# Expert rows by an inverted table: scatters into a sorted copy are replaced by one-hot products and gathers

## The chip, the cores and the metric

The kernel runs on one core of a Trainium2 chip. The metric is device time in microseconds, here 2294.48 us as the median of three runs (2291.92 to 2296.41). One more execution was taken with the profiler; it took 2297.31 us.

## The reference

A batch of 8 sequences of 512 rows and width 256 goes through a cross-attention layer and then through a mixture of experts. What matters here is the second part:

```python
def _L0_ffn_ref(x, shared_up, shared_down, routed_up, routed_down, router_w):
    H, F, E_SHARED, E_ROUTED, K = (256, 1024, 1, 8, 2)
    shared_out = shared_out + _expert(x, shared_up[i], shared_down[i])
    probs = jax.nn.softmax(jnp.einsum('bsh,he->bse', x, router_w), axis=-1)
    top_k_prob, top_k_idx = jax.lax.top_k(probs, K)
    onehot = jax.nn.one_hot(top_k_idx, E_ROUTED, dtype=x.dtype)
    gates = jnp.einsum('bsk,bske->bse', top_k_prob, onehot)
    for e in range(E_ROUTED):
        routed_out = routed_out + gates[..., e:e + 1] * _expert(x, routed_up[e], routed_down[e])
    return shared_out + routed_out + x
```

`_expert` is an up-product (256 to 1024), a GELU and a down-product (1024 to 256). Every row passes the shared expert and two of eight routed ones, so 4096 rows give 8192 entries.

## The kernel before

Attention runs for the first 1590 us or so. Behind it each engine walks through the same list of expert tiles (`tiles`, L1370). First come six tiles of the shared expert, one per batch of 512 rows (batches 0 to 5), then 27 routed tiles, 12 of 512 rows and 15 of 256, each with one expert's weights, and then two late shared tiles (batches 6 and 7). A tile has eight steps (four when it is half): step f does an up-product of 128 hidden columns (`up_product`, L1631, six matmuls of 512 columns), ScalarE takes the GELU twice (`hidden`, L1717 and L1718: once whole, once rounded), the difference of the two is taken (L1788 on VectorE; for the first 15 steps L1564 on GpSimd), and a down-product (`down_product`, L1654, twelve matmuls of 256 columns) adds to the output. TensorE's order is fixed by the program: in step f it issues `up_product(t, f)` and then `down_product(t, f-2)`; the first two up-products of the next tile stand between the last two down-products of this one. Batch 0 also carries the last of attention and the router's logits.

Routing is computed on VectorE between the shared sum of batch 0 and the difference of step 15 (L1811 to L1856): the two best experts of every row, ranks by a product with a triangle of ones (`rank_rows`, L1617), and for each entry its place in an order sorted by expert (`idx`). Behind `idx` GpSimd runs eight batches of scatters (L1572 to L1591): for each batch and each of its four columns of 128 rows and each of two experts an indirect DMA writes the rows, with four more numbers each (token and experts), to `sorted_rows`, which was filled with zeros during attention (L587). When all 64 scatters have landed (`s_scatall`), the sync engine's queue loads the rows of the first two routed tiles; further tiles are loaded in `refill` two tiles ahead. TensorE turns the rows (`transpose_rows`, L1668). For the first routed tile this stands in batch 5 behind step f=3. The results of a tile go back by indirect DMAs on GpSimd (`give_back`, L1600), to addresses that VectorE works out per tile from the four extra numbers (`address`, L1929). In batch 2 VectorE also works out, in `tables`, which expert each tile has and where its rows start. GpSimd, TensorE, VectorE and ScalarE each work strictly in their program's order; semaphores join them.

Of the kernel before, what the change touches and what calls it, by code (L numbers as in the profile page):

```python
# [12 lines left out]
I32 = mybir.dt.int32  # L13
# [5 lines left out]
ZERO = 325  # L19
# [6 lines left out]
class Shapes:  # L26


    def __init__(self, x, ctx, cos, Wq, routed_up):
        self.B, self.N, self.D = x.shape  # L30
        self.S = ctx.shape[1]
        self.HD = 2 * cos.shape[1]
        self.INNER = Wq.shape[1]
        self.PAIRS = self.INNER // P
        self.KD = self.D // P
        self.QT = self.N // P
        self.KT = self.S // P
# [9 lines left out]
        self.DW = self.D + 4  # L47
        assert 2 * self.HD == P and self.KD == 2 and self.N == 512 and self.KT == 8 and self.PAIRS == 8


def prepare(nc, sh, x, ctx_in, cos, sin, lat_g, lat_b, ctx_g, ctx_b, Wq, Wkv, Wo, wpack, keep):
# [3 lines left out]
    with ExitStack() as es:  # L55
# [73 lines left out]
        def _(pool):  # L129
# [5 lines left out]
                               pattern=[[-1, P]], channel_multiplier=1).then_inc(s_cc, 1)  # L135
            pool.wait_ge(s_cc, 2)
            pool.memset(keep["zero"][:], 0.0).then_inc(s_const, 1)
# [112 lines left out]
def attention(nc, sh, es, mem, x, ctx_in, bo, router_w, wpack, ctxT, latT, start, xn_d, xnT, xs, den_d, rden_d, keep):  # L250
# [172 lines left out]
    s_zero = sem("s_zero")  # L423
# [141 lines left out]
    def gpsimd(pool):  # L565
        flat = xs.rearrange("r d -> (r d)").rearrange("(c p z) -> c p z", p=P, z=ZERO)
        PARTS = flat.shape[0] // B
        assert PARTS * B == flat.shape[0] and PARTS <= PAIRS
# [16 lines left out]
        def slot(b, p):  # L585
            if p < PARTS:
                pool.dma_start(flat[b * PARTS + p], keep["zero"][:]).then_inc(s_zero, 16)  # L587
# [11 lines left out]
        def zeroed():  # L599
            pool.wait_ge(s_zero, 16 * flat.shape[0])  # L600

        return dict(last_rstd=last_rstd, zeroed=zeroed)
# [605 lines left out]
def expert_tables(sh, sb):  # L1208
    QT, NT, ROUTED = sh.QT, sh.B * sh.QT, sh.BIG + sh.SMALL
    return (sb("spare", [P, QT]), sb("aside", [P, QT]), sb("whither", [P, QT]), [sb(f"dest{i}", [P, QT], I32) for i in range(2)],  # L1210
            sb("e_less", [P, sh.E]), sb("meta", [P, NT, sh.DW - sh.D]), [sb(f"gate{i}", [P, NT]) for i in range(2)],
            [sb(f"idx{i}", [P, NT], I32) for i in range(2)], sb("tile_u", [P, ROUTED]), sb("tile_e", [P, ROUTED]),
            sb("tile_ei", [P, ROUTED], I32), sb("tile_at", [P, ROUTED], I32))


def experts(nc, sh, es, mem, att, start, xn_d, xnT, xs, ys, shared_up, shared_down, routed_up, routed_down, out, ident, logits, tables):
# [7 lines left out]
    U, UNITS, BIG, SMALL, DW = sh.U, sh.UNITS, sh.BIG, sh.SMALL, sh.DW  # L1224
# [5 lines left out]
    LIFT = 64  # L1230
# [6 lines left out]
    spare, aside, whither, dest, e_less, meta, gate, idx, tile_u, tile_e, tile_ei, tile_at = tables  # L1237
# [26 lines left out]
    rows = over(AT["q_all"], ("rows0", [P, QT, DW]), ("rows1", [P, QT, DW]))  # L1264
    pair = over(AT["sums"], ("pair0", [P, 2 * QT * DW])) + over(AT["x_all"], ("pair1", [P, 2 * QT * DW]))
# [6 lines left out]
    acc = [t[:] for t in (acc0, acc1, acc2, acc3, acc4, acc5)] + [t[:, :, 0:D] for t in rows]  # L1272
# [3 lines left out]
    def routing(shape, n=0):  # L1276
# [5 lines left out]
        if len(shape) == 1:  # L1282
# [5 lines left out]
    stage = [t[:] for t in rows] + [t[:, h * QT * DW:(h + 1) * QT * DW].rearrange("p (t d) -> p t d", d=DW)  # L1288
                                    for t in pair for h in range(2)]
    STAGES = len(stage)  # L1290
# [3 lines left out]
    probs = routing([NT, E])  # L1294
    mx, tot, rtot = routing([NT], 1), routing([NT], 1), routing([NT], 1)
    below, tmp = routing([NT, E]), routing([NT, E])
    sel = [routing([NT, E]) for n in range(2)]
    best = [routing([NT], 1) for n in range(2)]
    both = routing([NT, E])
# [3 lines left out]
    posf = routing([NT], 1)  # L1303
    count, base = routing([E], 1), routing([E], 1)
    units, twos = routing([E], 1), routing([E], 1)
    u_end, t_end, s_end = routing([E], 1), routing([E], 1), routing([E], 1)
    u_at, t_at, s_at = routing([E], 1), routing([E], 1), routing([E], 1)
    taken, rest = routing([E], 1), routing([E], 1)
    big_a, small_a = routing([E], 1), routing([E], 1)
    hit, hit2 = routing([ROUTED, E], 1), routing([ROUTED, E], 1)  # L1310
    many = routing([E, KU], 1)
# [4 lines left out]
    rank_ps = [bank[:, 0:NT * E] for bank in proj]  # L1316

# [5 lines left out]
    s_idx, s_table = sem("f_idx"), sem("f_table")  # L1323
    s_stage = [sem(f"f_stage{i}") for i in range(STAGES)]
    s_again = [sem(f"f_again{i}") for i in range(B - STAGES)]
    s_scat = [sem(f"f_scat{i}") for i in range(STAGES)]
    s_meta = sem("f_meta")
    s_scatall = sem("f_scatall")
# [10 lines left out]
    s_addr, s_dest = sem("f_addr"), sem("f_dest")  # L1339
    s_back, s_free = sem("f_back"), sem("f_free")  # L1340
# [93 lines left out]
    def sync(sp, finish):  # L1434
# [5 lines left out]
        def row_of(r, half):  # L1440
            return sp.value_load(tile_at[0:1, bass.ds(r, 1)], min_val=0, max_val=(UNITS if half else UNITS - 2) * U)

        def load_rows(at, i, half):
            n = QT // 2 if half else QT
            sp.dma_start(rows[i][:, 0:n], xs[bass.ds(at, n * P)].rearrange("(p t) d -> p t d", p=P)).then_inc(s_rows[i], 16)

# [6 lines left out]
        for b in range(HEAD - 2):  # L1453
            sp.wait_ge(s_up, FT * (b + 1))
            load_part(b + 2, b % 2)
            if b == 0:

                for name in ("scores", "den", "o", "proj", "out", "xn", "lg"):
                    sp.wait_ge(*done[name])
                for i in range(STAGES):  # L1460
                    sp.dma_start(stage[i][:, :, 0:D], xn_d[i].rearrange("(p t) d -> p t d", p=P)).then_inc(s_stage[i], 16)
# [14 lines left out]
        sp.wait_ge(s_scatall, 1)  # L1476
        for i in range(2):
            load_rows(row_of(i, False), i, False)

        def refill(r, i, half):  # L1480
# [3 lines left out]
            at = row_of(r + 2, half)  # L1484
# [3 lines left out]
            sp.wait_ge(s_tr, r + 1)  # L1488
            sp.wait_ge(s_dest, r + 1)
            load_rows(at, i, half)  # L1490

        with sp.Fori(0, BIG // 2 - 1) as k:
            for i in range(2):
                refill(k * 2 + i, i, False)
        with sp.Fori(0, SMALL // 2) as k:
            for i in range(2):
                refill(k * 2 + (BIG - 2 + i), i, True)
        refill(ROUTED - 3, 0, True)
# [10 lines left out]
        sp.wait_ge(s_dest, ROUTED)  # L1509
        for b in range(HEAD, B):  # L1510
            load_acc(b)
        sp.wait_ge(s_back, 64 * BIG + 32 * SMALL)
# [24 lines left out]
    def gpsimd(pool, tail):  # L1537
        def constants():
# [6 lines left out]
            pool.memset(meta[:, :, 2:], 0.0)  # L1545

            def number(dst, pattern, base=0, per_partition=0):
                return pool.iota(dst, pattern=pattern, base=base, channel_multiplier=per_partition, allow_small_or_imprecise_dtypes=True)

            number(e_less[:], [[1, E]], base=-E)  # L1550
            number(meta[:, :, 0], [[2 * N, B], [2, QT]], base=2, per_partition=2 * QT)
            number(spare[:], [[2, QT]], base=2 * (B * N + 1), per_partition=2 * QT)
            number(unit_steps, [[0, E], [U, KU]])
            number(two_steps, [[0, E], [2 * U, KU // 2]], base=U)
            number(big_no, [[1, BIG], [0, E]])
            number(small_no, [[1, SMALL], [0, E]]).then_inc(s_cc, 1)
# [14 lines left out]
        tail["zeroed"]()  # L1571
        pool.wait_ge(s_idx, 1)  # L1572
        for b in range(B):
            i = b % STAGES
            if b < STAGES:
                pool.wait_ge(s_stage[i], 16)
            else:
                pool.wait_ge(s_again[i], 16)
            pool.tensor_copy(stage[i][:, :, D:], meta[:, b * QT:(b + 1) * QT]).then_inc(s_meta, 1)
            pool.wait_ge(s_meta, b + 1)  # L1580
# [4 lines left out]
            if 1 <= b <= B - STAGES:  # L1585
                nxt = b - 1 + STAGES
                pool.wait_ge(s_scat[b - 1], 16 * 2 * QT)
                pool.dma_start(stage[b - 1][:, :, 0:D], xn_d[nxt].rearrange("(p t) d -> p t d", p=P)).then_inc(s_again[b - 1], 16)
        for i in range(STAGES):
            pool.wait_ge(s_scat[i], 16 * 2 * QT * (1 + (i < B - STAGES)))  # L1590
        pool.sem_inc(s_scatall, 1)  # L1591


        pool.sem_inc(s_free, 2)

        def give_back(t):
            pool.wait_ge(s_dest, t.r + 1)
            pool.wait_ge(s_y, t.T + 1)
            for q in range(QT // 2 if t.half else QT):
                pool.indirect_dma_start(ys, bass.IndirectOffsetOnAxis(ap=dest[t.u][:, q:q + 1], axis=0),  # L1600
                                        y_sb[t.u][:, q], None).then_inc(s_back, 16)
            pool.wait_ge(s_back, 64 * (t.r + 1) if not t.half else 64 * BIG + 32 * (t.r + 1 - BIG))
# [470 lines left out]
```

## Time and profile before

| | |
|---|---|
| median of three runs | 2294.48 us |
| profiled execution, its own time | 2297.31 us |
| its span | 2295.6 us |
| TensorE matmul busy | 2214.2 us (96%) |
| VectorE busy | 1802.2 us (79%) |
| ScalarE busy | 1373.7 us (60%) |
| GpSimd busy | 275.8 us (12%) |
| granted clock, mean | 0.984 |

Busy time is an average over stages, so the table alone doesn't say what a change in one place is worth; for that the waits, the order of time and the costs of single operations are read, below. A granted clock of 1.00 is TensorE's 2.4 GHz, 0.50 its 1.2 GHz. In the page's lines PE is TensorE, DVE is VectorE, ACT is ScalarE, POOL is GpSimd, SPq the sync engine's queue.

### The profile page before, as it was taken

The page shows a single profiled execution, that of the slowest core. Times are in us where ns is not written, and L with a number is a line of the kernel's source. Part 1 is how long each engine was busy: PE and PEld are TensorE (multiplying, and loading weights), DVE is VectorE, ACT ScalarE, POOL GpSimd, SP SyncE. Part 2 cuts the span into 40 slices and gives each one's busy share as a digit, 9 for nine tenths or more (in the row PEclk, how much of TensorE's full clock was granted, in tenths as well). Part 3 has the DMA queues.
Part 4 walks back from the last instruction along what each step waited for, and adds up shares of the span by engine and source line. Part 5 has one row for each costly group of instructions (what it writes and reads, how often), then busy time and mean ns, then how long its engine had stood idle before and what let it go on. Part 6 is the DMA issues. An engine that isn't in the chain of part 4 may idle for free. (4 is left out here: it accounts for less than half of the span.)

```text
span 2295.6 us, 40683 instructions
## 1 busy us (share of the span) xinstructions
PE 2214.2 (96%) x13782; PEld 1575.8 (69%) x13782; DVE 1802.2 (79%) x2413; ACT 1373.7 (60%) x2038; POOL 275.8 (12%) x302
## 2 busy tenths in 40 slices
PE   3999999999999999999999999999997999999997
PEld 2666665665666666566566666655886989999996
DVE  4799889899888988989989897898443555557776
ACT  4676667567557666756755764565433555567772
POOL 2000000000000000000000000001373112122210
PEclk7999999999999999999999999999998999999998
DMA  6235335423523533442352363223463334447666
GB/s 240 80 107 171 91 90 150 132 76 110 168 75 105 181 90 90 138 140 75 105 181 71 102 185 89 61 74 125 158 239 118 122 128 147 128 132 215 224 195 225
DMA packets 148991, 306.06 MB, mean 133 GB/s; under 512 B 34754, under 2 KB 71234, under 8 KB 145794
## 3 DMA queue, kind: packets, MB, share of 16 engines
q1 hardware_dynamic: 138688, 273.77, 39.2%
q0 software_dynamic: 10176, 30.45, 3.6%
q8 instruction: 98, 1.61, 0.3%
q14 instruction: 29, 0.22, 0.0%
HBM read 190.36 MB, written 79.20 MB: 117 GB/s over the span
## 5 line engine op out<-in xcount | busy, mean ns | idle before, releaser
L806 ACT ACTIVATE probs<-scores 128x1024 f32<-128x1024 f32 x512 | 504.2, 1024 | 201.2 <-PE scores L632 105.3
L1072 DVE TENSOR_TENSOR sums<-sums,probs 128x1024 f32<-128x1024 f32 x384 | 470.5, 1225 | 13.6
L676 PE MATMUL sum_ps<-probs,v_nat 128*64 128x512 f32 x2056 | 469.8, 598 | 1.1 <-DVE probs L970 1.1
L632 PE MATMUL scores<-q_split,k_split 64*128 64x512 f32 x3072 | 425.6, 408 | 0.1
L970 DVE TENSOR_SCALAR probs<-probs 128x2048 f32<-128x2048 f32 x256 | 313.2, 1223 | 142.0 <-ACT probs L806 141.3
L632 PEld LDWEIGHTS scores<-q_split,k_split 64*128 64x128 f32 x3072 | 267.9, 184 | 158.4 <-issue 60.8
L1654 PE MATMUL sum_ps<-down,hid_split 128*128 128x256 f32 x2640 | 354.1, 284 | 7.7 <-DVE acc L1797 3.6
L1654 PEld LDWEIGHTS sum_ps<-down,hid_split 128*128 128x128 f32 x2640 | 341.6, 192 | 25.9 <-issue 8.6
L1631 PE MATMUL scores<-xT,up 128*128 128x512 f32 (+1 forms) x1680 | 350.0, 350 | 0.0
L1788 DVE TENSOR_TENSOR hid_split<-hid,hid_split 128x512 fp32r<-128x512 f32 x205 | 142.1, 693 | 227.1 <-ACT hid_split L1718 227.1
L676 PEld LDWEIGHTS sum_ps<-probs,v_nat 128*64 128x64 f32 x2056 | 136.0, 136 | 267.6 <-issue 264.6
L1717 ACT ACTIVATE hid<-scores 128x512 f32<-128x512 f32 x220 | 131.5, 598 | 276.2 <-PE scores L1631 276.2
L1631 PEld LDWEIGHTS scores<-xT,up 128*128 128x128 f32 x1680 | 263.1, 192 | 30.4 <-issue 0.8
L583 POOL TENSOR_TENSOR n_rstd<-n_var,a_neg_half 128x4 f32<-128x4 f32 x37 | 48.0, 1297 | 1403.0 <-DVE n_var L1015 1403.0
L612 PE MATMUL proj<-ctx_all,w_all 128*128 128x512 f32 x768 | 198.6, 408 | 18.2 <-PEq L55 15.6
L612 PEld LDWEIGHTS proj<-wv,ctx_all 128*128 128x128 f32 x1536 | 197.9, 192 | 24.9 <-issue 19.8
L612 PE MATMUL proj<-wv,ctx_all 128*128 128x256 f32 x1536 | 211.7, 288 | 0.0
L612 PEld LDWEIGHTS proj<-ctx_all,w_all 128*128 128x128 f32 x768 | 142.1, 192 | 70.0 <-issue 41.3
L1600 POOL DMA_INDIRECT returned_rows<-y_sb,dest x78 | 86.1, 1103 | 406.2 <-DVE dest L1937 254.1
L1718 ACT ACTIVATE hid_split<-scores 128x512 fp32r<-128x512 f32 x220 | 130.4, 593 | 0.0
L812 ACT ACTIVATE q_split<-proj 128x512 fp32r<-128x512 f32 x64 | 37.7, 590 | 149.0 <-PE scores L632 145.3
L816 ACT ACTIVATE v_nat<-proj 128x512 f32<-128x512 f32 x128 | 76.6, 599 | 83.4 <-PE proj L612 83.4
(201 smaller groups left out, 2316.3 us busy)
## 6 DMA issues: line engine op xcount, KB each, us to landing
k_two<-k_two SPq DMA_DIRECT2D x256, 128.0 KB, 2.3
w_all<-wpack SPq DMA_DIRECT2D x62, 512.0 KB, 4.6
raw<-L_ffn_routed_up SPq DMA_DIRECT2D x27, 1024.0 KB, 6.2
raw<-L_ffn_routed_down SPq DMA_DIRECT2D x27, 1024.0 KB, 5.4
rden<-rden_rows SPq DMA_DIRECT2D x128, 128.0 KB, 3.0
ctx_parts<-stage SPq DMA_DIRECT2D x28, 512.0 KB, 5.7
ctx_all<-ctx_parts SPq DMA_DIRECT2D x14, 1024.0 KB, 6.9
sorted_rows<-zero POOLq DMA_DIRECT2D x64, 162.5 KB, 2.9
```

The lines of the kernel that those rows point to most:

```text
L612: last = pe.matmul(out, stationary(a, k), moving(m, k), start=n == 0, stop=n == 3 * KD - 1)
L632: last = pe.matmul(scores[j % 2][:, head], k_split[i][own, a, j * P:(j + 1) * P], q_split[i][own, m], start=n == 0, stop=n == 2)
L676: last = pe.matmul(sum_ps[64 * head:64 * head + 64, p % 2], v_nat[p // 2 % 2][:, j, cols:cols + 64], probs[:, j % PROBS, head], start=j == ...
L806: act.activation(probs[:, j % PROBS], scores[j % 2][:], ACT.Exp, scale=float(HD) ** -0.5).then_inc(s_exp, 1)
L970: v.tensor_scalar(pr, pr, EXP_LO, EXP_HI, ALU.max, ALU.min).then_inc(s_clip, 2)
L1072: v.tensor_tensor(to, to, probs[:, j % PROBS], ALU.add).then_inc(s_add, 1)
L1600: pool.indirect_dma_start(ys, bass.IndirectOffsetOnAxis(ap=dest[t.u][:, q:q + 1], axis=0), y_sb[t.u][:, q], None).then_inc(s_back, 16)
L1631: last = pe.matmul(to, up[t.wu][:, wp, k * F + g * P:k * F + (g + 1) * P], xT[t.u][:, xp, k, 0:U if t.half else N], start=n == 0, stop=n = ...
L1654: last = pe.matmul(yp[:, q], hs[:, hpart, at:at + P], down[t.wu][:, wp, g * D:(g + 1) * D], start=g == 0 and n == 0 and q % 2 == 0, stop=g ...
L1717: act.activation(hid[f % 2][:], hp[f % 4], ACT.Gelu)
L1718: act.activation(hid_split[f % 4][:, 0], hp[f % 4], ACT.Gelu).then_inc(s_hhi, 1)
L1788: v.tensor_tensor(hid_split[f % 4][:, 1], hid[f % 2][:], hid_split[f % 4][:, 0].bitcast(F32), ALU.subtract).then_inc(s_hlo, 1)
```

## The change

The sorted copy is gone, and with it the zero-filling, the staging, the scatters and the extra numbers in each row. In its place a table is made that says, for each of 78 columns of 128 places (four columns for a big tile, two for a half one), which row stands there. For each of 64 groups g (32 columns of tokens, two experts each) GpSimd makes a one-hot of 128x128 that tells the entry's row in its column, VectorE makes two of 128x78 that tell its column, multiplied with the token's number, and TensorE adds their product to the table in PSUM (`enter`, one matmul with 156 columns). Eight buffers of each kind are reused in turn. The products stand in batch 2, eight ahead of each up-product; VectorE's one-hots for them stand behind its difference of the step before, the first eight behind the routing in batch 1. In batch 3 VectorE reads the table into two lists of addresses (`read_table`), from which GpSimd gathers the rows of each tile straight from `normed` and gives the results back. The start of each expert's places is computed for the tiles' own order, so part of `tables` moves ahead into the routing, and the rest (`expert_of`) from batch 2 to batch 3. The sync engine no longer loads rows.

```diff
-    rows = over(AT["q_all"], ("rows0", [P, QT, DW]), ("rows1", [P, QT, DW]))
+    rows = over(2 * QT * D, ("rows0", [P, QT, D]), ("rows1", [P, QT, D]))
+    at_col1, = over(AT["q_all"] - 2 * QT * D, ("at_col1", [P, 2, 2, COLS]), dt=F32R)
...
+    turned = proj[1][:, 0:2 * COLS]
...
-        tail["zeroed"]()
-        pool.wait_ge(s_idx, 1)
-        for b in range(B):
...
-            for t in range(QT):
-                for n in range(2):
-                    pool.indirect_dma_start(xs, bass.IndirectOffsetOnAxis(ap=idx[n][:, b * QT + t:b * QT + t + 1], axis=0),
-                                            stage[i][:, t], None).then_inc(s_scat[i], 16)
...
-        pool.sem_inc(s_scatall, 1)
+        pool.wait_ge(*done["den"])
+        pool.wait_ge(s_places, 1)
+        for g in range(2 * NT):
+            c, n = g // 2, g % 2
+            if g >= GROUP:
+                pool.wait_ge(s_entered, g - GROUP + 1)
+            pool.tensor_scalar(at_row[:, g % GROUP], row_no, row_of[:, n, c:c + 1], None, ALU.is_equal).then_inc(s_rowhot, 1)
...
+        def gather(t):
+            for q, c in enumerate(columns(t)):
+                pool.indirect_dma_start(rows[t.u][:, q], None, normed,
+                                        bass.IndirectOffsetOnAxis(ap=source[:, c:c + 1], axis=0)).then_inc(s_rows[t.u], 16)
...
+        for t in routed[0:2]:
+            gather(t)
+        back = [0, 0]
+        for t in routed:
+            if t.r + 2 < ROUTED:
+                pool.wait_ge(s_tr, t.r + 1)
+                gather(routed[t.r + 2])
+            give_back(t)
+            if t.r > 0:
+                pool.wait_ge(s_back[1 - t.u], back[1 - t.u])
+                pool.sem_inc(s_free, 1)
+            back[t.u] += 16 * len(columns(t))
...
+        def enter(group):
+            for g in range(GROUP * group, GROUP * group + GROUP):
+                pe.wait_ge(s_rowhot, g + 1)
+                pe.wait_ge(s_colhot, g + 1)
+                pe.matmul(turned, at_row[:, g % GROUP], at_col[g % GROUP].rearrange("p a c -> p (a c)"), start=g == 0, stop=g == 2 * NT - 1).then_inc(s_entered, 1)
...
             for f in range(2, t.steps):
+                if t.batch == 2:
+                    enter(f - 2)
                 up_product(t, f)
                 down_product(t, f - 2)
...
             for f in range(2):
+                if t.batch == 2:
+                    enter(FT - 2 + f)
                 if n is not None:
                     up_product(n, f)
                 down_product(t, t.steps - 2 + f)
...
+        def one_hots(group):
+            for g in range(GROUP * group, GROUP * group + GROUP):
+                c, n = g // 2, g % 2
+                if g >= GROUP:
+                    v.wait_ge(s_entered, g - GROUP + 1)
+                place = col_of[:, n, c:c + 1]
+                v.tensor_scalar(at_col[g % GROUP][:, 0], col_no, place, number[:, c % QT:c % QT + 1], ALU.is_equal, ALU.mult)
+                v.tensor_scalar(at_col[g % GROUP][:, 1], col_no, place, float(N * (c // QT + 1) + SECOND * n),
+                                ALU.is_equal, ALU.mult).then_inc(s_colhot, 1)
...
+        one_hots(0)
         for s in range(POOL_LOW, 2 * FT + 2):
             v.wait_ge(s_hlo, s)
             hidden(s, s)
...
                 hidden(t.c0 + f, f)
-                if t.batch == 2 and f - 2 < 5:
-                    tables(f - 2)
+                if t.batch == 2 and f - 1 < FT:
+                    one_hots(f - 1)
+                if t.batch == 3 and f == 2:
+                    read_table()
+                if t.batch == 3 and f - 3 in range(3):
+                    expert_of(f - 3)
...
-                if rows_next and f == t.steps + 1:
-                    address(n)
```

## Rows read from the trace of the kernel before

**Rows 1.** Waits of TensorE in the expert stage: total, times, longest (us).
```profile
PE proj L1668 <- DMA rows<-sorted_rows: 13.2, 1, 13.2
```
**Rows 2.** Stages: length, then each engine's busy time, granted clock, DMA share, GB/s.
```profile
1740.00:1760.00 20.00, 7.58 (x35) 6.74 (x36) 2.13 (x5) 1.61 (x3) 5.35 (x6) 0.66 0.44 149
...
66.00:1590.00 1524.00, 1516.61 (x9095) 936.56 (x9096) 1357.43 (x1645) 965.55 (x1345) 80.20 (x99) 1.00 0.38 113
```
**Rows 3.** TensorE in order of time around the wait: start, length (us), instructions.
```profile
1752.42 1.97 PE L1668 MATMUL proj<-ident,rows 128*128 128x128 f32 x8 [13.21 <-DMA rows<-sorted_rows]
1754.04 2.91 PE L1631 MATMUL scores<-xT,up 128*128 128x512 f32 x6
...
1758.33 1.55 PE L1631 MATMUL scores<-xT,up 128*128 128x512 f32 x6
...
1779.73 1.03 PE L1668 MATMUL proj<-ident,rows 128*128 128x128 f32 x8
```
**Rows 4.** Groups of instructions by form, GpSimd: busy us, mean ns, then idle before.
```profile
L1583 POOL DMA_INDIRECT sorted_rows<-rows,idx x32 | 33.3, 1042 | 9.7 <-issue 8.2 <-POOL rows L1579 1.1 <-DMA sorted_rows<-rows,idx 0.3
```
**Rows 5.** All engines in order of time, the end of batch 1.
```profile
1656.93 1.55 PE L1631 MATMUL scores<-xT,up 128*128 128x512 f32 x6
...
1657.40 0.69 DVE L1788 TENSOR_TENSOR hid_split<-hid,hid_split 128x512 fp32r<-128x512 f32 x1
...
1658.60 0.60 ACT L1717 ACTIVATE hid<-scores 128x512 f32<-128x512 f32 x1 [1.73 <-PE scores L1631]
1659.09 0.59 ACT L1718 ACTIVATE hid_split<-scores 128x512 fp32r<-128x512 f32 x1
...
1659.75 1.55 PE L1631 MATMUL scores<-xT,up 128*128 128x512 f32 x6
1659.78 0.69 DVE L1788 TENSOR_TENSOR hid_split<-hid,hid_split 128x512 fp32r<-128x512 f32 x1 [1.70 <-ACT hid_split L1718]
...
1661.13 1.60 PE L1654 MATMUL sum_ps<-down,hid_split 128*128 128x256 f32 x12
...
1662.57 1.55 PE L1631 MATMUL scores<-xT,up 128*128 128x512 f32 x6
```
**Rows 6.** VectorE in order of time, the opening; xN is a run of N operations.
```profile
8.70 0.54 DVE L153 BATCH_NORM_AGGREGATE mv<-stats 128x2 f32<-128x6 f32 x7
...
11.37 1.70 DVE L173 TENSOR_SCALAR trig<-trig 128x256 f32<-128x256 f32 x8
12.99 1.38 DVE L160 TENSOR_SCALAR xn<-x,xmv,xr 128x256 f32<-128x256 f32 x4
```
**Rows 7.** Groups by form, GpSimd, as in rows 4.
```profile
L1564 POOL TENSOR_TENSOR hid_split<-hid,hid_split 128x512 fp32r<-128x512 f32 x15 | 19.4, 1295 | 95.5 <-ACT hid_split L1718 95.5
...
L1558 POOL TENSOR_SCALAR_AFFINE_SELECT raw<-raw 128x128 f32<-128x128 f32 x1 | 0.3, 292 | 0.1
```
**Rows 8.** GpSimd beside VectorE in order of time, attention, two places.
```profile
268.56 1.02 POOL L583 TENSOR_TENSOR n_rstd<-n_var,a_neg_half 128x4 f32<-128x4 f32 x1 [92.19 <-DVE n_var L1015]
...
365.01 1.48 POOL L583 TENSOR_TENSOR n_rstd<-n_var,a_neg_half 128x4 f32<-128x4 f32 x1 [22.58 <-DVE n_var L1015]
...
365.22 1.23 DVE L970 TENSOR_SCALAR probs<-probs 128x2048 f32<-128x2048 f32 x1 [0.31 <-ACT probs L806]
```
**Rows 9.** VectorE in order of time: routing in batch 1, tables in batch 2.
```profile
1642.05 1.19 DVE L1820 TENSOR_TENSOR raw<-raw,e_less 128x256 f32<-128x256 f32 x1
...
1653.12 0.43 DVE L1847 TENSOR_TENSOR raw<-raw 128x256 f32<-128x256 f32 x1
...
1666.47 0.17 DVE L1839 TENSOR_TENSOR_SCAN raw<-raw 128x8 f32<-128x8 f32 x1
1666.68 0.17 DVE L1868 TENSOR_TENSOR raw<-raw 128x8 f32<-128x8 f32 x1
```
**Rows 10.** GpSimd in order of time, beside the first of rows 9.
```profile
1641.66 1.30 POOL L1564 TENSOR_TENSOR hid_split<-hid,hid_split 128x512 fp32r<-128x512 f32 x1 [1.53 <-ACT hid_split L1718]
```
**Rows 11.** The opening: one stage as in rows 2, and TensorE's products in it.
```profile
54.00:58.00 4.00, 2.47 (x6) 1.99 (x7) 2.45 (x2) 1.97 (x3) 0.00 (x0) 0.50 0.33 92
...
55.53 2.93 PE L612 MATMUL proj<-lats,w_all 128*128 128x512 f32 x6 [4.55 <-ACT k_two L809]
```

More of the change, by code:

```diff
@@ L18 @@
 P = 128
-ZERO = 325
 EPS = 1e-5
@@ L1208, in expert_tables, with experts @@
 def expert_tables(sh, sb):
[L1209 to L1216, printed above, removed]
+    NT, ROUTED = sh.B * sh.QT, sh.BIG + sh.SMALL
+    return (sb("e_less", [P, sh.E]), [sb(f"gate{i}", [P, NT]) for i in range(2)], sb("source", [P, sh.COLS], I32),
+            sb("dest", [P, sh.COLS], I32), sb("tile_e", [P, ROUTED]), sb("tile_ei", [P, ROUTED], I32))
+def experts(nc, sh, es, mem, att, start, xn_d, xnT, ys, shared_up, shared_down, routed_up, routed_down, out, ident, logits, tables):
     KD, QT, D, B, N, E, F = sh.KD, sh.QT, sh.D, sh.B, sh.N, sh.E, sh.F
-    U, UNITS, BIG, SMALL, DW = sh.U, sh.UNITS, sh.BIG, sh.SMALL, sh.DW
+    U, BIG, SMALL, COLS = sh.U, sh.BIG, sh.SMALL, sh.COLS
     FT = F // P
@@ L1589, in gpsimd @@
-        for i in range(STAGES):
-            pool.wait_ge(s_scat[i], 16 * 2 * QT * (1 + (i < B - STAGES)))
-        pool.sem_inc(s_scatall, 1)
-        pool.sem_inc(s_free, 2)
[L1596 to L1602, printed above, removed]
-            pool.sem_inc(s_free, 1)
@@ new lines, in gpsimd, with columns @@
+        pool.wait_ge(s_source, 1)
+        normed = xn_d.rearrange("b n d -> (b n) d")
+        def columns(t):
+            first = QT * t.r if not t.half else QT * BIG + QT // 2 * (t.r - BIG)
+            return range(first, first + (QT // 2 if t.half else QT))
+        def gather(t):
+            for q, c in enumerate(columns(t)):
+                pool.indirect_dma_start(rows[t.u][:, q], None, normed,
+                                        bass.IndirectOffsetOnAxis(ap=source[:, c:c + 1], axis=0)).then_inc(s_rows[t.u], 16)
@@ new lines, in give_back @@
+        def give_back(t):
+            pool.wait_ge(s_y, t.T + 1)
+            for q, c in enumerate(columns(t)):
+                pool.indirect_dma_start(ys, bass.IndirectOffsetOnAxis(ap=dest[:, c:c + 1], axis=0),
+                                        y_sb[t.u][:, q], None).then_inc(s_back[t.u], 16)
+        routed = [big(r // 2, r % 2) for r in range(BIG)] + [small(j // 2, j % 2) for j in range(SMALL)]
+        pool.sem_inc(s_free, 2)
+        for t in routed[0:2]:
+            gather(t)
+        back = [0, 0]
@@ L1854, in vector @@
-            if n == 0:
-                then(last)
-        last.then_inc(s_idx, 1)
+            then(v.tensor_reduce(posf[:, n], tmp, AX.X, ALU.add))
+        whole, part = source[:, 0:2 * NT], dest[:, 0:2 * NT]
+        then(v.tensor_copy(whole, posf.rearrange("p n t -> p (n t)")))
+        then(v.tensor_scalar(part, whole, 7, None, ALU.arith_shift_right))
+        then(v.tensor_copy(col_of.rearrange("p n t -> p (n t)"), part))
+        then(v.tensor_scalar(part, whole, P - 1, None, ALU.bitwise_and))
```

221 lines of the change are left out of this document (91 added, 130 removed).

## The prediction

> **What bounds the kernel now.** I read the waits of TensorE first. In the expert stage one wait stands out: 13.2 us, in which the first transposes of gathered rows (L1668) wait for a DMA out of the sorted copy [rows 1]. It is one wait, once, not one per tile. The stage table then shows its price twice: in the 20 us around it TensorE is busy 7.58 us and its granted clock is 0.66 [rows 2]. In the order of time the clock's part can be counted: after the wait the eight transposes take 1.97 us instead of 1.03, and the first six up-products 2.91 instead of 1.55 [rows 3]. So the wait costs 13.21 + 0.94 + 1.36 = 15.5 us. Its cause is GpSimd: 64 scatters of about 1.04 us (half of them stand in [rows 4], the other half are alike) run one behind the other, and all 64 must land before a row is read back. Nowhere else is there as much to win: from 66 to 1590 us TensorE is busy 1516.6 of 1524 us [rows 2], so the zero-filling that the change removes there has at most 7.4 us to give, and it runs beside a full TensorE.
>
> The second view to read is one step of a shared tile, engine by engine [rows 5], because the change puts new work into it. A step is one up-product and one down-product, 2.82 us (1656.93 to 1659.75). ScalarE starts its two GELUs 1.67 us after the up-product's start, VectorE's difference (L1788) runs at 1659.78 to 1660.47, which is 3.54 us after it. TensorE doesn't wait for it, since the down-product of a step stands two steps behind.
>
> **The change part by part.** *Removed:* zero-filling, 64 scatters, eight staging loads, the reads from the sorted copy and the three small VectorE operations of each tile (`address`). I cost this at a gain of 15.5 us, all of it the one wait. The new gathers are 128 rows each; eight of them, taken at the 1.04 us of a scatter, stand ahead of the first two tiles. The table is read in batch 3 at f=2, the rows are needed in batch 5 at f=3, two tiles or some 47 us later, so nothing is late there. In the routed tiles a gather of tile r+2 stands ahead of the giving back of tile r on GpSimd's queue: eight indirect DMAs of 1.04 us in a big tile of eight steps of 2.82. That is hidden by two buffers; without the cover it would be 4.2 us a tile.
>
> *Added, batch 2.* This is what decides. Per step TensorE gets eight products (`enter`), each with a one-hot from GpSimd and a pair from VectorE. The order matters: VectorE makes group k in `one_hots(f-1)` behind `hidden(f)`, and TensorE wants that group ahead of `up_product(f+1)`. But `hidden(f)` waits for the GELU of `up_product(f)`. So up, GELU, difference, sixteen one-hots, last product, next up become one chain, where before TensorE ran ahead. In [rows 5] the next up-product starts at 1659.75, before VectorE has even begun the difference at 1659.78. Queued behind the waiting `enter` on TensorE is everything: the up-product and the down-product.
>
> Let q be VectorE's time for one pair. A step is then 3.54 + 8q, plus 0.10 for the hand-over (ScalarE's end at 1659.68 to VectorE's start [rows 5]) and 0.20 for the last product, an estimate between the 0.12 of one 256-column product (twelve in 1.44, 1661.13 to 1662.57 [rows 5]) and twice that. It was 2.82. Seven steps (groups 1 to 7) grow by 1.02 + 8q each: 7.1 + 56q.
>
> The price q is not in the trace as such. Eight constant-only operations of 256 elements take 1.70 us, 0.20 apart; four that take both scalars from SBUF take 1.38, some 0.32 apart; seven operations on six elements 0.54, 0.064 apart [rows 6]. So a scalar read from SBUF costs 0.06, and the rest is 0.07 + 0.13 for 256 elements. For 78 elements: 0.07 + 0.04 + 0.12 = 0.23 with two such scalars, 0.17 with one, together q = 0.40. If the 0.32 were instead one element a cycle without a price for the scalar, the pair would be 2 x 0.14 = 0.28: the lower end. The upper end is contention: GpSimd makes its own one-hot for the slot that TensorE has just freed, so it runs exactly while VectorE makes its pairs. Its nearest row is the 128x128 select at 0.29 us [rows 7]; if each stands in front of a pair, q = 0.69. I take q = 0.45, near the end without contention: in [rows 8] it was GpSimd's operation that was stretched from 1.02 to 1.48 us, up to the end of VectorE's constant-scalar operation, which kept its 1.23.
>
> *Added, batch 1.* Ahead of the difference of step 15 VectorE now has thirteen more small operations, 0.21 from start to start, and three of 256 elements at 0.43 + 0.04 [rows 9]: 2.7 + 1.4 = 4.1 us, and behind them group 0 of the one-hots, 8q. That difference ended at 1658.09 and its down-product starts at 1661.13 [rows 5], so 2.94 us are free. TensorE stands for 4.1 + 8q - 2.94, and group 0's eight products add 8 x 0.12 = 0.96: 2.1 + 8q.
>
> *Moved:* the tables of experts go from batch 2 to batch 3, with eight more operations of 78 elements to read the table. VectorE's work there is spread over four steps with 2.1 us free in each (2.82 less 0.69); I cost it at nothing (2.3 us if that cover is gone). The experts' weights are asked for about one tile later, still nine steps (25 us) ahead of their first use.
>
> *Sum:* cost 9.2 + 64q, gain 15.5. At q = 0.45 that is 38.0 - 15.5 = +22.5 us. The profiled execution took 2297.3 us with a span of 2295.6, 2.8 us above the median; the sum on it is 2319.8, and on the median 2294.5 it is 2317.0. At q = 0.28 the result is 2306.1, at 0.40 2313.8, at 0.69 2332.4.
>
> **The rivals.**
> *Faster, because the one-hots are hidden.* VectorE is busy 0.69 of the 2.82 us of a plain step [rows 5], and by that share there is room. Then only the products cost: 64 x 0.12 = 7.7 against 15.5, and the time is 2286.7. The place is the step of batch 2; it decides at q = 0.10, where 9.2 + 64q is 15.5. Against it: that is 0.05 an operation, less than the 0.064 of operations on six elements [rows 6]. Chance 0.05.
>
> *The port.* Each one-hot of GpSimd blocks VectorE's pair: q = 0.69, 2332.4. For it: a difference of two SBUF operands on VectorE took 1.19 us where one of the same shape takes 0.43, and it ended as GpSimd's operation did [rows 9, 10]. Against it: the constant-scalar operation of [rows 8] wasn't stretched. Chance 0.12.
> The Trainium skill, page "SBUF — State Buffer", section "SBUF: two separate sides", speaks for this rival: VectorE in a two-port mode and GpSimd take a shared port pair as an exclusive lock, and whoever starts first keeps it for the whole instruction. By that rule the time would be the rival's; [rows 10] agrees, and in [rows 8] GpSimd, which started first, was nevertheless the one to be held up.
>
> *The clock.* TensorE will have gaps in every step of batch 2. After a gap of 4.55 us in the opening the clock stood at 0.50 and six 512-column products took 2.93 us [rows 11], as after the big wait [rows 3]. If it falls so in batch 2 and before it, each of the eight up-products that the chain holds takes 1.36 more: +10.9, 2327.9. Against it: my gaps are shorter, about 1 us, with products strewn behind them. Chance 0.14.
>
> *GpSimd becomes the bound.* If a compare with a scalar from SBUF takes as long as the 128x512 difference, 1.30 us [rows 7], a step is 10.7 us and group 0 comes 9.5 late: 7 x 7.9 + 9.5 - 15.5 = +49, 2344. Chance 0.05.
>
> *It does not do what it says.* The rows come late all the same and the 15.5 us stay: 2294.5 + 38.0 = 2332.5. Against it stand the 47 us above. Chance 0.02.
>
> **How the numbers follow.** The forecast, q from 0.28 to 0.5 at the full clock, has 0.57: 2306 to 2320 around 2317. Port, clock and a failure to remove the wait (0.28 together) lie at 2328 to 2333. The range 2305 to 2336 holds these and leaves out GpSimd as the bound, the faster case and 0.05 for a part that I have overlooked. 0.2% is 4.6 us, about what a measurement of this kernel can tell from no change. Faster 0.06, within it 0.05 (a q near 0.1, or a gain in attention on top), slower 0.89.
>
> **What would show it.** Right: no wait at L1668 for rows; in batch 2 steps of about 7 us instead of 2.8, with TensorE waiting for VectorE's one-hots; pairs 0.40 to 0.5 apart; one wait of some 5 us in batch 1 for the difference of step 15; tiles from batch 3 on as before. Wrong: steps of batch 2 near 3.8 us (2.82 and eight products), which would mean that the chain isn't there; steps above 9 us with VectorE's operations stretched (the port) or with VectorE idle and TensorE waiting for GpSimd (the bound); products at 2.9 us for six (the clock).

## The result and the profile after

The changed kernel takes 2323.51 us (median; 2322.13 to 2327.04) against 2294.41 before: a ratio of 1.013, 95% interval 1.0117 to 1.0143, or 29.1 us more. Its profiled execution took 2322.5 us, with a span of 2320.8.

The page of the changed kernel, busy time by engine and the granted clock in 40 slices:

```profile
PE 2236.8 (96%) x13846; PEld 1591.0 (69%) x13846; DVE 1818.0 (78%) x2462; ACT 1373.5 (59%) x2038; POOL 308.8 (13%) x306
...
PEclk7999999999999999999999999999989999999999
```

These lines hide the loss. Against the table of before, VectorE has 16 us more work, GpSimd 33, and TensorE's share is the same 96%. The waits of TensorE in the expert stage (total, times, longest), which answer to [rows 1], say more:

```profile
PE proj L1611 <- DVE at_col L1883: 4.6, 6, 1.2
PE sum_ps L1647 <- DVE hid_split L1788: 4.4, 1, 4.4
PE proj L1664 <- DMA rows<-normed,source: 4.1, 2, 2.9
```

The 13.2 us for rows are gone. In their place stand waits for VectorE's one-hots, one for a difference in batch 1, and two for gathered rows. Together they are 13.1 us, no more than the wait that went, because most of the new loss stands inside rows that count as busy: eight products that come 0.40 us apart are shown below as one row of 3.18 us, while four that wait for nothing take 0.41 us (last experiment). TensorE in order of time (start, length, instructions), from the last up-product of batch 1 (L1624) on; L1611 are the table's products, L1647 the down-products:

```profile
1654.04 1.55 PE L1624 MATMUL scores<-xT,up 128*128 128x512 f32 x6
1660.00 2.75 PE L1647 MATMUL sum_ps<-down,hid_split 128*128 128x256 f32 x12 [4.41 <-DVE hid_split L1788]
1662.55 1.54 PE L1611 MATMUL proj<-at_col,at_row 128*128 128x156 f32 x8
1663.93 1.59 PE L1624 MATMUL scores<-xT,up 128*128 128x512 f32 x6
...
1668.12 1.05 PE L1611 MATMUL proj<-at_col,at_row 128*128 128x156 f32 x3 [1.17 <-DVE at_col L1883]
...
1671.31 2.79 PE L1624 MATMUL scores<-xT,up 128*128 128x512 f32 x6
...
1676.57 3.18 PE L1611 MATMUL proj<-at_col,at_row 128*128 128x156 f32 x8 [1.04 <-DVE at_col L1883]
1679.59 1.59 PE L1624 MATMUL scores<-xT,up 128*128 128x512 f32 x6
...
1686.69 2.10 PE L1624 MATMUL scores<-xT,up 128*128 128x512 f32 x6
...
1719.07 2.79 PE L1624 MATMUL scores<-xT,up 128*128 128x512 f32 x6
1723.14 1.55 PE L1624 MATMUL scores<-xT,up 128*128 128x512 f32 x6
...
1773.54 1.55 PE L1624 MATMUL scores<-xT,up 128*128 128x512 f32 x6
1776.36 1.04 PE L1664 MATMUL proj<-ident,rows 128*128 128x128 f32 x8
...
1798.20 1.55 PE L1624 MATMUL scores<-xT,up 128*128 128x512 f32 x6
```

The same up-products in the kernel before, as far as the account below starts or ends a stretch with them, and one from its last 84 us:

```profile
1683.01 1.55 PE L1631 MATMUL scores<-xT,up 128*128 128x512 f32 x6
...
1736.23 1.55 PE L1631 MATMUL scores<-xT,up 128*128 128x512 f32 x6
...
1776.91 1.55 PE L1631 MATMUL scores<-xT,up 128*128 128x512 f32 x6
...
2263.42 2.59 PE L1631 MATMUL scores<-xT,up 128*128 128x512 f32 x6
```

Read the starts of the up-products in the changed kernel: 1663.93, 1671.31, 1679.59 and so on, seven steps in 55.14 us where the kernel before took 20.44 (1662.57, the last of [rows 5], to 1683.01). Then read their lengths. Six products take 1.55 to 1.59 at the full clock, 2.79 at half; 2.10 is a mixture. The stage of these steps, in the columns of [rows 2] (granted clock third from the end):

```profile
1663.90:1719.10 55.20, 46.38 (x185) 35.88 (x184) 28.00 (x120) 7.60 (x14) 32.98 (x55) 0.81 0.06 19
```

Set side by side at the starts of the same up-products, the two traces give the whole account (us):

| stretch | before | after | difference |
|---|---|---|---|
| to the last up-product of batch 1 | 1659.75 | 1654.04 | -5.7 |
| from there to the first of batch 2 | 2.82 | 9.89 | +7.1 |
| seven steps of batch 2 | 20.44 | 55.14 | +34.7 |
| the step behind them | 2.82 | 4.07 | +1.25 |
| from there to the up-product ahead of the first transposed rows | 50.40 | 50.40 | 0.0 |
| eight up-products on, past those transposes | 40.68 | 24.66 | -16.0 |
| from there to the end of the span | 518.7 | 522.6 | +3.9 |

The sum is +25.2, the difference of the two spans. The profiled execution before was 2.9 us above its median and the one after 1.0 below, which makes 29.1 of it. The first row is a difference between executions and no part of the change; an experiment below shows it for its 4.0 us in attention, and other traces make it likely for the rest.

In the last row two tiles wait for their rows. By the distances between transposes (11.95 us from half tile to half tile elsewhere) they cost 6.0 us: 4.1 of waiting, and most of the rest in slower products behind the first wait, where the granted clock was 0.65 for 4.9 us. Against this stand 2.1 us that the kernel before lost in its last 84 us, 1.5 of them in a stretch with an up-product at half clock (2.59 at 2263.42), which some executions of changed kernels show too (2.54 with the difference moved); the other 0.5 no run explains. TensorE, transposes of gathered rows, and GpSimd's queue ahead of the first of the two (L1569 asks for rows, L1575 gives results back):

```profile
2077.82 0.60 PE L1664 MATMUL proj<-ident,rows 128*128 128x128 f32 x4
2092.85 0.65 PE L1664 MATMUL proj<-ident,rows 128*128 128x128 f32 x4 [2.91 <-DMA rows<-normed,source]
...
2227.17 0.65 PE L1664 MATMUL proj<-ident,rows 128*128 128x128 f32 x4 [1.15 <-DMA rows<-normed,source]
```

```profile
2063.45 0.96 POOL L1569 DMA_INDIRECT rows<-normed,source  x1 [0.30 <-issue]
2079.46 1.00 POOL L1575 DMA_INDIRECT returned_rows<-y_sb,dest  x1 [15.05 <-ACT y_sb L1767]
...
2083.33 1.67 POOL L1575 DMA_INDIRECT returned_rows<-y_sb,dest  x1 [0.30 <-issue]
2085.31 1.69 POOL L1569 DMA_INDIRECT rows<-normed,source  x1 [0.30 <-issue]
2087.30 1.00 POOL L1569 DMA_INDIRECT rows<-normed,source  x1 [0.30 <-issue]
```

The rows wanted at about 2090 were asked for at 2085.31 and 2087.30. GpSimd stood idle for 15.05 us before that, waiting for ScalarE's results of an older tile, and the gather stood behind that waiting instruction. The second late tile is one of a row of half tiles, whose rows are asked for some 6 us before they are wanted, in this one as in its neighbours; here they landed 1.15 us late.

VectorE and GpSimd beside each other, in order of time. First VectorE, the end of group 0 in batch 1 and one step of batch 2; L1882 and L1883 are a pair:

```profile
1659.26 1.46 DVE L1788 TENSOR_TENSOR hid_split<-hid,hid_split 128x512 fp32r<-128x512 f32 x2
...
1675.33 0.69 DVE L1788 TENSOR_TENSOR hid_split<-hid,hid_split 128x512 fp32r<-128x512 f32 x1 [4.44 <-ACT hid_split L1718]
1675.94 0.32 DVE L1882 TENSOR_SCALAR at_col<-raw 128x78 fp32r<-128x78 f32 x1
1676.17 0.26 DVE L1883 TENSOR_SCALAR at_col<-raw 128x78 fp32r<-128x78 f32 x1
1676.34 0.32 DVE L1882 TENSOR_SCALAR at_col<-raw 128x78 fp32r<-128x78 f32 x1
...
1677.98 0.32 DVE L1882 TENSOR_SCALAR at_col<-raw 128x78 fp32r<-128x78 f32 x1
1678.21 0.25 DVE L1883 TENSOR_SCALAR at_col<-raw 128x78 fp32r<-128x78 f32 x1
1678.38 0.32 DVE L1882 TENSOR_SCALAR at_col<-raw 128x78 fp32r<-128x78 f32 x1
```

Then GpSimd's one-hots, from three places:

```profile
1659.31 1.10 POOL L1556 TENSOR_SCALAR at_row<-raw 128x128 fp32r<-128x128 f32 x1
...
1678.22 0.62 POOL L1556 TENSOR_SCALAR at_row<-raw 128x128 fp32r<-128x128 f32 x1
...
1687.14 0.60 POOL L1556 TENSOR_SCALAR at_row<-raw 128x128 fp32r<-128x128 f32 x1
```

From one L1882 to the next is 0.40, with GpSimd idle (1675.94 to 1676.34) as with GpSimd busy (1677.98 to 1678.38). That holds for most pairs; about one in eight takes 0.43 to 0.53. GpSimd's one-hot takes 0.60 alone, 0.62 beside such pairs, and 1.10 beside VectorE's differences.

### The profile page after: what moved, and what is told of

It is laid out like the page before. It is cut to its first block and busy times, and to the rows that moved or that the text cites. A ratio compares the mean times of both kernels' runs of the same rounds, so it can differ in the third digit from the quotient of the medians.

```text
span 2320.8 us, 40529 instructions
## 1 busy us (share of the span) xinstructions
PE 2236.8 (96%) x13846; PEld 1591.0 (69%) x13846; DVE 1818.0 (78%) x2462; ACT 1373.5 (59%) x2038; POOL 308.8 (13%) x306
## 3 DMA queue, kind: packets, MB, share of 16 engines
q8 instruction: 99, 1.62, 0.3%
## 5 line engine op out<-in xcount | busy, mean ns | idle before, releaser
L1647 PE MATMUL sum_ps<-down,hid_split 128*128 128x256 f32 x2640 | 359.0, 286 | 11.2 <-DVE hid_split L1788 4.4
L1647 PEld LDWEIGHTS sum_ps<-down,hid_split 128*128 128x128 f32 x2640 | 347.2, 194 | 29.9 <-issue 9.7
L1624 PE MATMUL scores<-xT,up 128*128 128x512 f32 (+1 forms) x1680 | 354.2, 353 | 0.0
L1624 PEld LDWEIGHTS scores<-xT,up 128*128 128x128 f32 x1680 | 265.1, 193 | 30.9 <-ACT probs L796 0.8
L602 PEld LDWEIGHTS proj<-wv,ctx_all 128*128 128x128 f32 x1536 | 196.6, 191 | 24.8 <-issue 19.8
L1575 POOL DMA_INDIRECT returned_rows<-y_sb,dest x78 | 97.4, 1248 | 292.8 <-ACT y_sb L1767 277.2
```

Source lines behind the costliest of these rows:

```text
L602: last = pe.matmul(out, stationary(a, k), moving(m, k), start=n == 0, stop=n == 3 * KD - 1)
L1624: last = pe.matmul(to, up[t.wu][:, wp, k * F + g * P:k * F + (g + 1) * P], xT[t.u][:, xp, k, 0:U if t.half else N], start=n == 0, stop=n = ...
L1647: last = pe.matmul(yp[:, q], hs[:, hpart, at:at + P], down[t.wu][:, wp, g * D:(g + 1) * D], start=g == 0 and n == 0 and q % 2 == 0, stop=g ...
```

## The experiments

The kernel before was run anew beside each set: 2292.74 beside the third operation, the zero-filling and the spread kernel, 2292.85 beside the repeated change and the two edits together, 2291.46 beside the other four. Every difference is against its own.

**One-hots ahead of the difference.** The theory: the chain up-product, GELU, difference, one-hots, product sets the step. With the one-hots in front, they no longer wait for the GELU and the difference, and the step must get shorter by far more than the difference's own 0.69 us.

```diff
             for f in range(2, t.steps + (2 if n is not None else 0)):
-                hidden(t.c0 + f, f)
                 if t.batch == 2 and f - 1 < FT:
                     one_hots(f - 1)
+                hidden(t.c0 + f, f)
```

> One edit to the changed kernel: in batch 2 VectorE makes a group of one-hots ahead of its difference of the step, not behind it. Theory (the order on VectorE makes a chain of up-product, GELU, difference and sixteen one-hots): the one-hots now run while ScalarE takes the GELU, so the chain breaks; what is left is the pace of GpSimd, eight one-hots of 0.60 us and so about 4.8 to 5.2 us a step instead of 7.9. Seven steps by 2.8: some 20 us less, 2303 us. Rival (the steps are long because of the work itself, wherever it stands): 2323 us.

Measured: 2302.0 us, ratio 1.0042 (1.0027 to 1.0057), +10.5 us: some 19 us of the loss are gone. Steps are 5.0 to 5.5 us. TensorE's waits in this kernel, and GpSimd in order of time:

```profile
PE proj L1611 <- POOL at_row L1556: 2.8, 10, 0.4
...
PE proj L1611 <- DVE at_col L1883: 2.5, 5, 0.7
```

```profile
1663.96 37.09 POOL L1556 TENSOR_SCALAR at_row<-raw 128x128 fp32r<-128x128 f32 x56 [0.88 <-PE proj L1611]
```

The chain is shown to be the cause. What is late next is GpSimd: 56 one-hots without a break in 37.09 us, 0.66 each, which is 5.3 for a group of eight and sets the step.

**Useless products in TensorE's gaps.** The theory: part of a step is the lowered clock. The rival: TensorE only waits, and more work can only add time. Eleven products of 512 columns, used by nobody, are put into each step, seven of them also among group 0's.

```diff
+            for n in range(4 if group else 0):
+                pe.matmul(proj[0][:], up[0][:, 0, 0:P], up[0][:, 0, 0:N], start=True, stop=True)
             for g in range(GROUP * group, GROUP * group + GROUP):
+                if g % GROUP:
+                    pe.matmul(proj[0][:], up[0][:, 0, 0:P], up[0][:, 0, 0:N], start=True, stop=True)
                 pe.wait_ge(s_rowhot, g + 1)
```

> The changed kernel with useless matmuls on TensorE in batch 2: four of 512 columns ahead of each group of products and one between any two, into a bank that nobody reads, 11 a step. They lie in TensorE's gaps (the pairs come 0.40 us apart). Theory (the steps of 7.9 us instead of 7.0 are the granted clock, which falls in the gaps): the clock stays at 1.00, the up-products take 1.55 us again and not 2.8, and the kernel gets faster by 6 to 7 us, 2317 us, although it does more. Rival (something else makes up the 0.9 us a step, such as VectorE or ScalarE): the same time or more, 2323 to 2330 us.

Measured: 2316.29 us, ratio 1.0106 (1.009 to 1.0123), +24.8 us. The intervals of this kernel and the changed one just overlap, so the medians alone would not carry it; the trace does. The stage of the seven steps (columns of [rows 2]) and two up-products:

```profile
1667.90:1718.00 50.10, 49.31 (x263) 38.43 (x262) 27.77 (x119) 7.60 (x14) 30.86 (x52) 1.00 0.06 22
```

```profile
1674.99 1.60 PE L1628 MATMUL scores<-xT,up 128*128 128x512 f32 x6
1682.10 1.58 PE L1628 MATMUL scores<-xT,up 128*128 128x512 f32 x6
```

The granted clock is 1.00 where it was 0.81, and a step takes 7.10 us where it took 7.1 to 8.4. Seven steps (1667.90 to 1717.51) take 49.61 instead of 55.14, and the step behind them no longer has the 1.25. Against these 6.8 stand 1.9 that the fillers cost in group 0 (3.3 us from its first product to the next up-product, not 1.38). More work in less time: the clock is shown. What it costs differs from one execution to the next. In the profiled execution of the repeated kernel (below, 2327.51 us) the clock of these steps was 0.74 and they took 57.67; in the profiles of three more kernels that keep these steps (zero-filling, difference of step 15, earlier gathers) they took 53.66, 56.04 and 57.10. 49.61 lies below all of them.

**A third operation in each pair.** The theory: VectorE's pairs stand on the chain, 64 of them, 0.23 each if one useless operation like L1882 is added.

```diff
                 place = col_of[:, n, c:c + 1]
+                idle = (probs_flat, below_flat, tmp_flat)[g % GROUP // 3][:, g % GROUP % 3 * COLS:(g % GROUP % 3 + 1) * COLS]
+                v.tensor_scalar(idle, col_no, place, number[:, c % QT:c % QT + 1], ALU.is_equal, ALU.mult)
```

> The changed kernel with a third operation in each pair: the first one-hot is made once more, into memory that nobody reads, at 0.23 us. Theory (VectorE's pairs are in the chain in batch 2 and in front of the difference of step 15, so that the time grows by 64 times the price of a pair): 64 x 0.23 = 14.7 us slower, 2338 us. Rival (TensorE waits for GpSimd's one-hots as well as for VectorE's, and those set the pace at 0.60 us each): under 5 us slower.

Measured: 2339.64 us, ratio 1.0203 (1.0186 to 1.022), +46.9 us, 17.7 more than the change. TensorE's largest wait, and its up-products:

```profile
PE proj L1611 <- DVE at_col L1885: 22.8, 52, 1.5
```

```profile
1674.32 2.85 PE L1624 MATMUL scores<-xT,up 128*128 128x512 f32 x6
1684.85 2.85 PE L1624 MATMUL scores<-xT,up 128*128 128x512 f32 x6
```

64 x 0.23 is 14.7, as much as if all of it stood on the path. The other 3.0 go with a clock that is lower still: the up-products are now at half clock step after step, not in some, and the granted clock was 0.75 from 1674.3 to 1715.9. No run separates the two.

**The difference of step 15 on GpSimd.** My account of batch 1's wait named one thing: VectorE comes late to the difference of step 15. With this edit GpSimd makes it. If that is the cause, some 4 us go; if the first group's one-hots are just as late, nothing does.

```diff
-    POOL_LOW = 2 * FT - 1
+    POOL_LOW = 2 * FT
```

> One edit to the changed kernel: the difference of step 15 is made by GpSimd, not by VectorE behind the longer routing. Theory (TensorE's wait of 4.4 us in batch 1 is VectorE arriving late with that one difference): the wait goes and with it the slow down-product behind it, 5 to 6 us less, 2318 us. Rival (the next thing of VectorE, the difference of step 16 or the first one-hots, is as late): 2322 us or more.

Measured: 2321.91 us, ratio 1.0133 (1.0116 to 1.015), +30.5 us, no better. TensorE in order of time:

```profile
1656.34 0.34 PE L1611 MATMUL proj<-at_col,at_row 128*128 128x156 f32 x1 [0.61 <-DVE at_col L1883]
...
1659.98 0.34 PE L1611 MATMUL proj<-at_col,at_row 128*128 128x156 f32 x1 [0.75 <-POOL at_row L1556]
...
1661.63 2.85 PE L1624 MATMUL scores<-xT,up 128*128 128x512 f32 x6
```

The wait for the difference is gone, and TensorE waits for group 0 instead, product by product, for VectorE and GpSimd in turn. The next up-product starts at half clock, and from the last up-product of batch 1 to it pass 8.88 us, not 9.89. The place was named rightly and its cause too narrowly: whatever of batch 1 comes behind the routing is late.

**Gathers asked for one tile earlier.** The theory: the two late gathers stand behind a waiting giving back on GpSimd's queue.

```diff
         for t in routed[0:2]:
             gather(t)
+        pool.wait_ge(s_tr, 1)
+        gather(routed[2])
...
-            if t.r + 2 < ROUTED:
-                pool.wait_ge(s_tr, t.r + 1)
-                gather(routed[t.r + 2])
+            if t.r + 3 < ROUTED:
+                pool.wait_ge(s_tr, t.r + 2)
+                gather(routed[t.r + 3])
```

> One edit to the changed kernel: GpSimd issues the gather of tile r+3 ahead of giving back tile r (before: of tile r+2). Theory (two gathers came late, 2.9 and 1.2 us, because they stood behind a giving back that waited for its tile): both waits go, about 4 us less, 2319 us. Rival (the gathers are late because the DMA itself takes long, or the issues take GpSimd's time): the waits stay or move, 2323 us.

Measured: 2316.25 us, ratio 1.0112 (1.0095 to 1.0129), +24.8 us, 4.3 less than the change, where the two waits took 4.1 and cost 6.0 with what came behind them. The two intervals overlap here too; what decides it is that no wait for rows is left among TensorE's waits, while its seven steps of batch 2 were no shorter (57.10).

**The zero-filling put back.** The first row of the account above could be a gain of the change: 64 fills fewer beside attention.

```diff
         def slot(b, p):
+            if p < PARTS:
+                pool.dma_start(flat[b * PARTS + p], keep["zero"][:]).then_inc(s_zero, 16)
```

> The changed kernel with the zero-filling put back into attention: 64 DMAs of 162.5 KB on GpSimd's queue, into memory that nobody reads. In the two profiles the changed kernel leaves attention 4.0 us earlier and enters batch 1 5.7 us earlier. Theory (the filling cost attention about that much): 3 to 4 us slower than the changed kernel, 2327 us. Rival (the head start is the difference of two executions): the same within 1 us, 2323.5 us.

Measured: 2321.76 us, ratio 1.0128 (1.0112 to 1.0145), +29.0 us, the same as without. Nor does the fills' trace start the expert stage later: its first up-products begin at 1589.84, those of the changed kernel at 1589.43 in one profiled execution and 1591.30 in another, those of before at 1593.42. So 4.0 of the 5.7 us are a difference between executions. The other 1.7 lie in the opening of the expert stage, where the granted clock was 0.91 for 20 us before (1610 to 1630, an up-product of 2.58 us in it) and 1.00 after (1606 to 1626, 1.63). The repeated kernel shows 0.91 at the same place (from 1608.8, 2.69), though its code is that of the change, so this too can come and go between executions.

**The changed kernel again**, as a base for the next one.

> The changed kernel once more, as the baseline of this chip: 1.013 of the kernel before by all theories, some 29 us above it.

Measured: 2322.05 us, ratio 1.0126 (1.0109 to 1.0143), +29.2 us.

**Both edits together**: one-hots ahead of the difference, and gathers one tile earlier.

> Both small edits together: one-hots ahead of the difference, gathers one tile earlier. If the two costs lie in different stages and are independent, they add: from some 29 us above the kernel before, 19 go with the order and 4 with the gathers, which leaves 6 us above it. If the gathers are late because of what batch 2 leaves behind, the second edit brings nothing more: 10 us above.

Measured: 2297.46 us, ratio 1.002 (1.001 to 1.003), +4.6 us. The two add up, and still the kernel before is not beaten, because batch 1's wait (4.4 us in this trace) and GpSimd's pace (2.9 us of waits) remain.

**The products spread out.** Four products a step instead of eight, over 16 steps of batches 2 and 3 (the last of them at the start of batch 4); each group's one-hots ahead of the step's difference, the first ones no longer in batch 1; the difference of step 15 on GpSimd; gathers one tile earlier; the table read in batch 4, and the second tile's weights loaded behind it. The core of the edit:

```diff
-    POOL_LOW = 2 * FT - 1
+    POOL_LOW = 2 * FT
+    EACH = 4
...
-            for g in range(GROUP * group, GROUP * group + GROUP):
+            for g in range(EACH * group, EACH * group + EACH):
...
-                if t.batch == 2:
-                    enter(f - 2)
+                if t.batch == 2 and f > 2:
+                    enter(f - 3)
+                if t.batch == 3:
+                    enter(f + 5)
+                if t.batch == 4 and f == 2:
+                    enter(15)
...
-        one_hots(0)
...
+                if t.batch == 2:
+                    one_hots(f - 2)
+                if t.batch == 3:
+                    one_hots(f + 6)
                 hidden(t.c0 + f, f)
```

> A version that the theory asks for: four products a step over sixteen steps of batches 2 to 4 instead of eight over eight, VectorE's one-hots ahead of its difference, the difference of step 15 on GpSimd, gathers one tile earlier, the second routed tile's weights loaded only behind the reading of the table. Theory (the 64 products themselves cost 0.12 to 0.17 us each on a full TensorE and all else is hidden): from the changed kernel 35 us of batch 2, 6 of batch 1 and 4 of late gathers go, 8 to 11 come back: 2284 to 2289 us, less than the kernel before by 5 to 10. Rival (the table's making cannot be hidden beside the products of a shared tile): above 2294 us.

Measured: 2282.25 us, ratio 0.9954 (0.9937 to 0.997), 10.5 us below the kernel before: it beats both. TensorE in order of time, and its stage:

```profile
1662.91 0.57 PE L1619 MATMUL proj<-at_col,at_row 128*128 128x156 f32 x4
1663.32 1.59 PE L1632 MATMUL scores<-xT,up 128*128 128x512 f32 x6
...
1666.59 1.59 PE L1632 MATMUL scores<-xT,up 128*128 128x512 f32 x6
```

```profile
1663.30:1716.00 52.70, 52.42 (x345) 47.27 (x345) 41.68 (x150) 16.95 (x32) 38.44 (x58) 1.00 0.23 81
```

Four products cost 0.41 us, from 1662.91 to 1663.32; steps are mostly 3.27, TensorE is busy for 52.42 of 52.70 us, and its clock is 1.00. So all 64 products together cost about 7 us. With all that the making of the table adds, the stretch up to the up-product ahead of the first transposed rows is 8.1 us longer than before (96.04 from the up-product at 1644.44, where the kernel before has 87.94 from 1648.29), and the removed wait is worth 16.0. The difference is the 8 us or so that the idea can bring here; the measured 10.5 has an interval from 7 to 14 and agrees.

## Why the prediction was right, and where it was wrong

The sign held and so did the range (2305 to 2336). The time was 2323.5 where 2317.0 was forecast, so it lies outside the band of 2306 to 2320 that the forecast itself was given and inside the range only because that was drawn to hold the rivals. By the sum's own terms, from the traces (us):

| term | predicted | measured |
|---|---|---|
| wait for rows removed | -15.5 | -16.0 |
| batch 1, group 0 | +5.7 | +7.1 |
| batch 2, seven steps | +32.3 | +34.7 |
| the step behind them | 0 | +1.25 |
| routed tiles | 0 | +6.0 |
| last 84 us, no part of the change as far as is known | 0 | -2.1 |
| sum | +22.5 | +30.9 |

*The removed wait* was priced rightly: transposes of the first routed tile run without a wait, and what [rows 3] shows around it, half clock included, is gone.

*The chain in batch 2* is there as described. Its formula gives 3.84 + 8 x 0.40 = 7.04 us a step; the kernel with fillers, at the full clock, has 7.10, and so has the changed kernel's own step from 1679.59 to 1686.69, at a granted clock of 1.00.

*q* was taken at 0.45 and is 0.40, so 3.2 us too much (64 x 0.05). The 0.40 worked out from [rows 6] without contention was exact, both halves of it: 0.23 and 0.17. The surcharge for GpSimd beside it was the error. It was also luck: without it the sum would have been 2313.8, and the 3.2 us too much covered a third of the 9.7 by which that misses. *The port* did not come: 0.40 for most pairs with GpSimd busy, and 0.62 for GpSimd's one-hot beside them. So [rows 10], an operation with two SBUF inputs beside GpSimd, was the wrong row to price them by.
The Trainium skill, page "SBUF — State Buffer", section "SBUF: two separate sides", names VectorE's two-port modes and its operations with two SBUF inputs (these against a GpSimd operation that reads SBUF) as those that contend with GpSimd for the shared pair. The trace agrees in part for two inputs: GpSimd's one-hot went from 0.60 to 1.10 us when it started 0.05 us behind a difference, but the next difference, which began at 1659.98 inside that one-hot, still took 0.74 us. For VectorE's one-hots the trace shows no lock, and no row tells whether they ran in a two-port mode.

*"The forecast, q from 0.28 to 0.5 at the full clock"* is the step that failed first. The clock was the rival with 0.14, set apart as an alternative, and it came beside the forecast. My reason against it, gaps of "about 1 us, with products strewn behind them", is refuted by the 0.81 of this stage. Seven steps took 55.14 where the formula at q = 0.40 gives 49.3, so 5.9; the step behind them 1.25; in batch 1 the down-product takes 2.55 instead of 1.44 and the eight products 1.38 instead of the 0.96 of the sum, 1.5 together. That is 8.6 us of the rival's 10.9, not in each step but in most of them. The fillers show that it is the clock for batch 2, where they give back 6.8 of 7.1 us; the 1.5 of batch 1 are read from the lengths alone.

*"That is hidden by two buffers"*, said of the gathers in the routed tiles, failed too: 6.0 us in this trace. ("Nothing is late there", said of the first tiles, held.) I counted what stands behind a gather, the giving back of tile r, and priced it as hidden. What stands ahead of it is the giving back of tile r-1, which waits for ScalarE; where half tiles begin behind the last big one, that comes too late. Gathers one tile earlier took it away.

*Batch 1*: the wait is 4.41 where the formula, at q = 0.40, gives 4.1 + 3.2 - 2.94 = 4.4. Only its cause was too narrow, as moving the difference showed.

*GpSimd as the bound* (1.30 us for a one-hot) did not come. It is 0.60 where the select of [rows 7] suggested 0.29, which costs little in the changed kernel, where eight of them (4.82 us) fit into a step of 7.04, and sets the pace as soon as that chain is broken.

## What to carry to other kernels

Helper work for a later stage belongs ahead of the waiting instruction on its engine, not between two links of TensorE's chain: the 112 one-hots of VectorE in batch 2 cost 19 us less when they stood in front of the difference instead of behind it. Small products that serve the future are best spread thin, so that no engine's pace shows and TensorE has no gaps that also cost it the clock. For a DMA on an in-order queue, ask which waiting instruction stands ahead of it, not only what stands behind.

## What was not expected of the hardware

With waits of about 1 us in most steps of batch 2 the granted clock stood at 0.81 on average; useless products in their place brought it to 1.00 and shortened the step. On VectorE a one-hot of 78 elements takes 0.23 us with two scalars read from SBUF and 0.17 with one, and GpSimd running beside it leaves most of them as they are. On GpSimd a 128x128 compare with a scalar from SBUF takes 0.60 us, twice the select of the same size. A 156-column product takes 0.10 us at the full clock (0.41 for four) and 0.20 at half (1.62 for eight in the repeated kernel, 1664.65 to 1666.27, at a granted clock of 0.50; the 1.38 of the changed kernel ran at 0.59).
